# Attention in a macaron block on one Trainium2 core: 32-row score matmuls, and values added chunk by chunk

### What does this kernel compute?

```python
B, S, D = x.shape            # 4, 512, 128
H, hd = 16, 8
qkv = x @ Wqkv.T + bqkv
qkv = qkv.reshape(B, H, S, 3 * hd)      # head h: tokens 32h to 32h+31, 16 rows of each
q, k, v = jnp.split(qkv, 3, axis=-1)
scores = jnp.einsum('bhsd,bhtd->bhst', q, k) * (1.0 / math.sqrt(hd))
attn = jax.nn.softmax(scores, axis=-1)
vals = jnp.einsum('bhst,bhtd->bhsd', attn, v).reshape(B, S, D)
return vals @ Wo.T + bo
```

### Which lines change?

Score matmuls read `q_st` and `k_st` in `stack` directly, with only the 24 or 25 rows of one head as the contraction; `qz`, `kz`, their fills and their semaphores go. One step of `scores` and of the exponentials is one chunk of 128 keys for two heads, where it was two chunks for one head; `prob` is laid out by chunk. `values` adds one chunk for all four heads, in steps 5, 6 and 7 of a turn and step 1 of the next, and every chunk is counted. `max_write` takes its two waits in the other order, and the clearing of 2 x 128 x 2048 elements at the start becomes one of 128 x 1024.

```diff
-        prob = big[:, :].rearrange("p (a b c s) -> p a b c s", a=2, b=NB, c=2)
+        prob = big[:, :].rearrange("p (c b s) -> p c b s", c=NC, b=NB)
...
             def max_write(it, c):
+                sp.wait_ge(a_negm, tile_no(it, c) + 1)
                 if it is not None or c > 0:
                     sp.wait_ge(a_mrow[(c - 1) % 4], quarter_no(it, c - 1) * 64 + 64)
-                sp.wait_ge(a_negm, tile_no(it, c) + 1)
...
-            def fill_qz(it, c, b):
-                n = tile_no(it, c)
-                wait(sp, a_s, n * 16 + NC * b - 12)
-                sp.dma_start(qz[32 * b:32 * b + KROWS, b, :].bitcast(f32), qk_hop[c % 2, 0, 32 * b:32 * b + KROWS, :])\
-                    .then_inc(a_qz[b], 16)
...
-                    pool.memset(qz[:, :, :].bitcast(f32), 0.0)
-                    pool.memset(kz[:, :, :].bitcast(f32), 0.0).then_inc(init_ready, 1)
+                    pool.memset(stack[:, 3072:4096].bitcast(f32), 0.0).then_inc(init_ready, 1)
...
             def exps(it, c, k):
-                n, cp, b = tile_no(it, c), k // NB, k % NB
+                n, ch, pair = tile_no(it, c), k // 2, k % 2
                 act.wait_ge(a_st, n * 8 + k + 1)
-                wait(act, a_pv, n * 2 + cp - 1)
-                act.activation(prob[:, cp, b, :, :].rearrange("p c s -> p (c s)"), ST[k % 2][:, :], ACT.Exp,
+                wait(act, a_pv, n * NC + ch - 3)
+                act.activation(prob[:, ch, 2 * pair:2 * pair + 2, :].rearrange("p b s -> p (b s)"), ST[k % 2][:, :], ACT.Exp,
                                scale=HD ** -0.5).then_inc(a_exp, 1)
-            def fill_kz(it, c, b):
-                n, r = tile_no(it, c), c % 4
-                act.wait_ge(a_stacked[r], quarter_no(it, c) * 16 + 16)
-                wait(act, a_st, n * 8 + b - 3)
-                rows = slice(32 * b, 32 * b + KROWS + 1)
-                act.activation(kz[rows, b, :], k_st(r)[rows, :].bitcast(f32), ACT.Copy).then_inc(a_kz, 1)
...
+            def head(t, b, rows, c=None):
+                t = t[BLK * b:BLK * b + rows, :]
                 return t if c is None else t[:, P * c:P * (c + 1)]
...
-                pe.matmul(SB[u % 2][:, :], qz[:, b, P * ch:P * (ch + 1)], k_st(r), start=True, stop=True).then_inc(a_s, 1)
+                pe.matmul(SB[u % 2][:, :], head(q_st(r), b, KROWS, ch), head(k_st(r), b, KROWS), start=True, stop=True).then_inc(a_s, 1)
...
-                for cc in range(2):
-                    ch = 2 * cp + cc
-                    ins = pe.matmul(ST[k % 2][:, 512 * cc:512 * (cc + 1)], kz[:, b, P * ch:P * (ch + 1)], q_st(r),
-                                    start=True, stop=True)
+                for h in range(2):
+                    b = 2 * pair + h
+                    ins = pe.matmul(ST[k % 2][:, 512 * h:512 * (h + 1)], head(k_st(r), b, KROWS + 1, ch),
+                                    head(q_st(r), b, KROWS + 1), start=True, stop=True)
...
-                    ins = pe.matmul(PVB[32 * b:32 * b + 32, :], v_st[:, c % 4, b, 2 * cp + cc, :], prob[:, cp, b, cc, :],
-                                    start=(cp == 0 and cc == 0), stop=(cp == 1 and cc == 1))
+                    ins = pe.matmul(PVB[32 * b:32 * b + 32, :], v_st[:, c % 4, b, ch, :], prob[:, ch, b, :],
+                                    start=(ch == 0), stop=(ch == NC - 1))
...
-                    if k < 2 and ok(c - 1):
-                        values(it, c - 1, 1, k)
+                    if k == 1 and ok(c - 1):
+                        values(it, c - 1, NC - 1)
...
-                    if k in (5, 7) and ok(c):
-                        values(it, c, 0, (5, 7).index(k))
+                    if k >= 5 and ok(c):
+                        values(it, c, k - 5)
```

More of the change, by code:

```diff
@@ L95, in macaron_kernel @@
         xn_v = sb("xn_v", [P, TILES * D])
-        qz = sb("qz", [P, NB, S], f32r)
-        kz = sb("kz", [P, NB, S], f32r)
         xT_split = sb("xT_split", [P, 512], f32r)
@@ L214, in macaron_kernel @@
         init_ready, zeroed, hop_init = sem("init_ready"), sem("zeroed"), sem("hop_init")
-        a_qz, a_kz, v_ones = [sem(f"a_qz{b}") for b in range(NB)], sem("a_kz"), sem("v_ones")
+        v_ones = sem("v_ones")
         const_ready, pool_step = sem("const_ready"), sem("pool_step")
@@ L319, in sync_program @@
             sp.dma_start(x_tok[0:PADS, :].rearrange("(n p) d -> p n d", p=P),
-                         kz[:, 0:2, :].rearrange("p a (b d) -> p (a b) d", d=D).bitcast(f32)).then_inc(zeroed, 16)
+                         stack[:, 3072:4096].rearrange("p (a d) -> p a d", d=D).bitcast(f32)).then_inc(zeroed, 16)
             publish(sp, 0)
@@ L422, in turn @@
                 ok = lambda n: it is not None or 0 <= n < TILES
-                if ok(c + 2):
-                    fill_qz(it, c + 2, 3)
                 if ok(c + 5):
@@ L436, in turn @@
                     out_write(it, c - 1)
-                if ok(c + 3):
-                    fill_qz(it, c + 3, 0)
-                    fill_qz(it, c + 3, 1)
                 if ok(c - 1):
                     out_read(it, c - 1)
-                if ok(c + 3):
-                    fill_qz(it, c + 3, 2)
             results(None, 0)
@@ L563, in slots_pool @@
             else:
-                pool.wait_ge(a_pv, 2 * TILES)
+                pool.wait_ge(a_pv, NC * TILES)
             ahead = RING - 3
@@ L773, in o_evac @@
                 n = tile_no(it, c)
-                act.wait_ge(a_pv, n * 2 + 2)
+                act.wait_ge(a_pv, n * NC + NC)
                 wait(act, a_ohop, n * 16)
@@ L807, in turn @@
                         exps(it, c, k)
[L808 to L811, removed]
                     if k == 1 and ok(c - 2):
@@ L1046, in v_add @@
                     dve.wait_ge(v_ones, 1)
-                wait(dve, a_pv, n * 2 - 6 if not isinstance(n, int) or n >= 4 else 0)
+                wait(dve, a_pv, n * NC - 3 * NC if not isinstance(n, int) or n >= 4 else 0)
                 dve.tensor_tensor(v_st[:, c % 4, :, :, 0:HD],
@@ L1078, in turn @@
                 if it is None and c == TILES + 1:
-                    dve.wait_ge(a_pv, 2 * TILES)
+                    dve.wait_ge(a_pv, NC * TILES)
                     norm_dve(dve, 1, 0)
@@ L1208, in attention_pe @@
         def attention_pe(pe):
-            def cols(t, b, c=None):
-                t = t[:, b, :]
+            def head(t, b, rows, c=None):
+                t = t[BLK * b:BLK * b + rows, :]
                 return t if c is None else t[:, P * c:P * (c + 1)]
@@ L1216, in scores_for_max, with values @@
                 b, ch = u // NC, u % NC
[L1217 to L1220, removed]
+                if u == 0:
+                    pe.wait_ge(a_stacked[r], quarter_no(it, c) * 16 + 16)
                 wait(pe, a_max, n * 16 + u - 1)
-                pe.matmul(SB[u % 2][:, :], qz[:, b, P * ch:P * (ch + 1)], k_st(r), start=True, stop=True).then_inc(a_s, 1)
+                pe.matmul(SB[u % 2][:, :], head(q_st(r), b, KROWS, ch), head(k_st(r), b, KROWS), start=True, stop=True).then_inc(a_s, 1)
             def scores(it, c, k):
                 n, r = tile_no(it, c), c % 4
-                cp, b = k // NB, k % NB
+                ch, pair = k // 2, k % 2
                 if k == 0:
                     pe.wait_ge(a_mrow[r], quarter_no(it, c) * 64 + 64)
-                if cp == 0:
-                    pe.wait_ge(a_kz, n * NB + b + 1)
                 wait(pe, a_exp, n * 8 + k - 1)
-                for cc in range(2):
-                    ch = 2 * cp + cc
-                    ins = pe.matmul(ST[k % 2][:, 512 * cc:512 * (cc + 1)], kz[:, b, P * ch:P * (ch + 1)], q_st(r),
-                                    start=True, stop=True)
+                for h in range(2):
+                    b = 2 * pair + h
+                    ins = pe.matmul(ST[k % 2][:, 512 * h:512 * (h + 1)], head(k_st(r), b, KROWS + 1, ch),
+                                    head(q_st(r), b, KROWS + 1), start=True, stop=True)
                 ins.then_inc(a_st, 1)
-            def values(it, c, cp, cc):
+            def values(it, c, ch):
                 n = tile_no(it, c)
-                if cc == 0:
-                    pe.wait_ge(a_exp, n * 8 + 4 * cp + 4)
-                if cp == 0 and cc == 0:
+                pe.wait_ge(a_exp, n * 8 + 2 * ch + 2)
+                if ch == 0:
                     pe.wait_ge(a_v, n + 1)
@@ L1250, in values @@
                 for b in range(NB):
-                    ins = pe.matmul(PVB[32 * b:32 * b + 32, :], v_st[:, c % 4, b, 2 * cp + cc, :], prob[:, cp, b, cc, :],
-                                    start=(cp == 0 and cc == 0), stop=(cp == 1 and cc == 1))
-                if cc == 1:
-                    ins.then_inc(a_pv, 1)
+                    ins = pe.matmul(PVB[32 * b:32 * b + 32, :], v_st[:, c % 4, b, ch, :], prob[:, ch, b, :],
+                                    start=(ch == 0), stop=(ch == NC - 1))
+                ins.then_inc(a_pv, 1)
             def max_t(it, c):
```

### What did one profiled run look like?

One profiled execution on the slowest core, in us unless ns is written; L12 is line 12 of the kernel. 1 busy time (PEld: TensorE's weight loads), 2 busy tenths in 40 slices (PEclk: granted clock), 3 DMA queues, 4 the chain that ended last, 5 costly groups with the idle time before them and its releaser, 6 DMA issues.

```text
span 674.1 us, 12777 instructions
## 1 busy us (share of the span) xinstructions
PE 528.2 (78%) x3440; PEld 364.6 (54%) x3441; DVE 451.7 (67%) x979; ACT 359.5 (53%) x675; POOL 307.1 (46%) x658
## 2 busy tenths in 40 slices
PE   0601699999943899999999999998631599999960
PEld 0501588888842454445444544442331488888860
DVE  4699366666632888888888888881338466566645
ACT  1350355555521137888888888889410255555530
POOL 4373588888842112222222233111320478888840
PEclk9999999999985559999999999999855599999995
DMA  8660011111113343544455444410121011111106
GB/s 270 209 196 1 24 44 47 44 46 44 47 37 87 80 89 83 130 116 102 111 114 116 99 105 118 113 37 24 49 81 44 24 37 48 42 44 47 43 32 187
DMA packets 110375, 54.07 MB, mean 80 GB/s; under 512 B 72896, under 2 KB 96832, under 8 KB 110336
## 3 DMA queue, kind: packets, MB, share of 16 engines
q1 hardware_dynamic: 105216, 43.10, 25.3%
q0 software_dynamic: 5120, 10.50, 5.3%
HBM read 30.89 MB, written 22.68 MB: 79 GB/s over the span
## 4 chain that ended last, share of the span: by engine, by line
PE 52%; DVE 21%; issue 8%; POOL 8%; DMA 6%; ACT 3%; SPq 1%; POOLq 0%; DVEq 0%; ACTq 0%
PE S L1223 10%; PE PVB L1251 8%; PE MISC L1203 8%; DVE mx L1057 6%; PE ST L1236 4%; PE ST L1195 4%; POOL big L544 3%; PE S L1187 2%; PE S L1189 2%; PE ST L1189 2%; PE S L1188 2%; PE ST L1187 2%; PE ST L1188 2%; POOL y_tok L554 2%; DMA big<-x_tok,row_now 2%
## 5 line engine op out<-in xcount | busy, mean ns | idle before, releaser
L1057 DVE TENSOR_REDUCE mx<-S 128x1 f32<-128x512 f32 x256 | 170.9, 683 | 34.4 <-PE S L1223 32.6
L731 ACT ACTIVATE big<-ST 128x1024 f32<-128x1024 f32 x128 | 130.4, 1021 | 26.0 <-PE ST L1236 24.2
L1223 PE MATMUL S<-stack,qz 128*128 128x512 f32 x256 | 123.7, 491 | 8.1 <-DVE mx L1057 3.0
L1203 PE MATMUL MISC<-w_exp,stack 128*128 x640 | 95.8, 292 | 2.7 <-DVE big L1006 2.7
L997 DVE TENSOR_TENSOR big<-ST,big 128x512 f32<-128x512 f32 x80 | 55.3, 692 | 61.3 <-ACT big L703 46.1
L1223 PEld LDWEIGHTS S<-stack,qz 128*128 128x128 f32 x256 | 51.9, 204 | 78.5 <-DVE mx L1057 47.5
L544 POOL DMA_INDIRECT big<-x_tok,row_now x80 | 80.3, 1004 | 13.6 <-issue 13.6
L554 POOL DMA_INDIRECT y_tok<-big,row_now x80 | 79.9, 999 | 12.6 <-issue 9.7
L1203 PEld LDWEIGHTS MISC<-w_exp,stack 128*128 128x128 f32 x640 | 81.2, 189 | 3.5 <-issue 3.5
L1236 PE MATMUL ST<-stack,kz 128*128 128x512 f32 x256 | 82.5, 405 | 0.6 <-ACT big L731 0.2
L1000 DVE TENSOR_TENSOR stack<-ST,stack 128x512 fp32r<-128x512 f32 x80 | 55.4, 692 | 25.2 <-ACT stack L707 25.2
(11 more groups left out here) (164 smaller groups left out, 869.6 us busy)
## 6 DMA issues: line engine op xcount, KB each, us to landing
stack<-qk_hop SPq DMA_DIRECT2D x16, 512.0 KB, 4.0
qk_hop<-qk_hl SPq DMA_DIRECT2D x96, 64.0 KB, 2.0
big<-in_w_gate_up SPq DMA_DIRECT2D x8, 512.0 KB, 5.0
x_tok<-xn_v SPq DMA_DIRECT2D x4, 1024.0 KB, 6.8
att_hop<-o_sb SPq DMA_DIRECT2D x16, 256.0 KB, 4.2
qz<-qk_hop SPq DMA_DIRECT2D x64, 48.0 KB
big<-in_w_down SPq DMA_DIRECT2D x8, 256.0 KB, 5.4
yg<-y_tok SPq DMA_DIRECT2D x16, 128.0 KB, 2.2
```

What stands on the lines that cost most here:

```text
L731: act.activation(prob[:, cp, b, :, :].rearrange("p c s -> p (c s)"), ST[k % 2][:, :], ACT.Exp, scale=HD ** -0.5).then_inc(a_exp, 1)
L1057: dve.tensor_reduce(mx[:, c % 2, u:u + 1], SB[u % 2][:, :], X, ALU.max).then_inc(a_max, 1)
L1203: ins = pe.matmul(y_p, src[:, r, P * k:P * (k + 1)], flat[:, ds(w_down + (2048 + 256 * k), 2 * D)], start=(k == 0 and part == 0), stop=(k ...
L1223: pe.matmul(SB[u % 2][:, :], qz[:, b, P * ch:P * (ch + 1)], k_st(r), start=True, stop=True).then_inc(a_s, 1)
```

### What were the times without the change?

| | before |
|---|---|
| time, median of 3 runs | 675.0 us |
| span of the profiled execution | 674.1 us |
| TensorE matmuls busy | 528.2 us (78%) |
| VectorE busy | 451.7 us (67%) |
| ScalarE busy | 359.5 us (53%) |
| GpSimd busy | 307.1 us (46%) |
| chain that ended last | TensorE 52%, VectorE 21%, issue 8%, GpSimd 8%, DMA 6%, ScalarE 3% |
| TensorE granted clock, tenths, 40 slices | 9999999999985559999999999999855599999995 |

### What happened to the run time?

Run time went up by 16.4%.

The changed kernel takes 784.4 us (median of 4 runs, 783.8 to 786.0), where the kernel before took 674.7 us beside it. The ratio is 1.164, with a 95% interval of 1.162 to 1.166: slower by 109.7 us. The profiled execution has a span of 782.5 us.

A forecast was written before the change was run, and what follows sets the result against it. TensorE and VectorE were taken to share the bound of the attention turn. Savings of 5 us (turns), 4 us (ScalarE copies) and 1.5 us (query fills), about 10 us, gave 664.5 us, range 650 to 677 us.

The forecast's parts named there:

- the first of the sum, the turn: Attention stage, one turn per 128-token tile of about 14.9 us: net about 0.4 us less over 13 turns, 5 us.
- The half clock: Attention stage: TensorE, with a quarter of its rows used, is granted half clock throughout; lesser rival, no chance of its own.
- Strips side by side: Four value steps a turn: two score matmuls on different 32-row strips may overlap, 0.2 to 0.3 us less each, about 0.9 us.
- The value block moved from step 0 to step 6: Attention turn: step 6 grows from about 1.3 to about 1.85 us, step 0 had hidden its reciprocal; gives back about 0.5 us.
- The copies on ScalarE: Key copies, four of 0.62 us a tile, go: nothing in full turns, about 2 us in each of the last two, 4 us.
- The query fills: First tile's path: the fills drop out of it, worth 1 to 2 us.
- the shorter clearing: Start of the kernel: the shorter clearing lies off the path.

### Why was the prediction wrong?

It forecast 664.5 us, and 784.4 us was measured. The main cause of the loss is TensorE's clock. In the changed kernel it was granted 0.50, 1.2 GHz, from the start of attention to its last full turn; the kernel before ran its full turns there at 1.00, 2.4 GHz. A turn took 23.23 us instead of 14.92, and from the first of the 16 transposes of row maxima, one a turn, to the last it was 332.0 us instead of 221.8: 110 us more, the whole of the 109.7 us. That the narrow contraction does it is shown from both sides. With only the two score matmuls of the kernel before put on 24 and 25 rows, all else as it was, the clock was 0.50 and the time 799.3 us. With the whole change kept but the contraction over all 128 rows (which sums four heads, and so serves for timing alone), the clock was 1.00 and the time 677.3 us.

The step that failed is the first of the sum, the turn: it was to become 0.4 us shorter, 5 us over 13 turns. It took "the change keeps every matmul's streamed columns" to mean that each matmul keeps its price, and priced the turn from rows at full clock; the clock was a term put at nothing. The turn became 8.31 us longer. The blocks of values, whose own operands are the same in shape, went from 0.99 to 1.87 us. The half clock was named as a way to the other side, but only as a lesser one and without a price; the range ended at 677 us, and slower had a chance of 0.18 for all its causes. The trace of the kernel before had warned of it: in attention's first turns TensorE was recorded busy 13.64 of 15 us (230 to 245 us) and had the half clock, while 13.29 of 15 us (455 to 470 us) went with the full one, so recorded busy time alone didn't set the clock. The change took all but 24 or 25 of the 128 rows from all 32 score matmuls of a tile, and that had a right to a term of its own. An estimate with the prices at half clock that the runs have since shown: four blocks of values at 0.88 us more, 16 and 16 score matmuls at about 0.2 us more, and about 1 us for the small ones give some 11 us a turn, before what the strips save.

Under the section "Why this matters for your kernels" of "TensorE: Matmul & The Clock Gate" the Trainium skill counsels to keep TensorE continuously busy to get the full clock. By that rule the clock would have come up and stayed, and this case's traces don't bear the rule out for strips: the changed kernel shows 292.5 of 300 us recorded busy and the clock at 0.50. The measurement decides.

The other terms, one by one:

- Strips side by side, estimated at 0.2 to 0.3 us in a value step. The mechanism is right, and the size is about right or too small: a row-maximum matmul and a score pair on other strips started in the same moment. In stretches at full clock (seen in the kernel with the values done twice) the score matmuls of a step took 0.66 to 0.89 instead of 1.13 us, 0.2 to 0.5 us less. In the changed kernel, at half clock, they took 1.15 us (372.44 to 373.59 us), so there the overlap only made good what the clock cost these matmuls.
- The value block moved from step 0 to step 6, estimated to cost 0.5 us a turn. Right: with the change kept but the contraction over all rows a turn took 15.53 us, 0.61 more, and the reciprocal, hidden before, was on the chain of waits.
- The copies on ScalarE, worth nothing in full turns and 4 us at the end. Right in kind: in the same kernel the time from the last row maximum to the last values fell from 25.1 to 22.4 us, 2.7 us.
- The query fills, worth 1 to 2 us, and the shorter clearing, said to lie off the path. The first row maximum came 3.8 us sooner (215.0 instead of 218.8 us), but the causes are the other way round. The clearing was on the path: near 18.6 us VectorE writes four normalized tiles while GpSimd clears. They took 3.78 us beside the long clearing and 1.53 us beside the short one, and the same four writes without any clearing beside them took 1.11 us. TensorE then started on the first gathered tokens at 69.9 to 70.3 us in the five kernels with the short clearing, and at 71.8 to 72.4 us in the three with the long one. That is about 2 us. The fills gave less than forecast: from the DMA that brings the first keys and queries into `stack` to the first row maximum it was 5.20 us before and 4.52 us in the kernel with all rows, 0.7 us less. The rest of the 3.8 us is at least in part chance, since two kernels that kept both the fills and the long clearing had their first row maximum at 217.2 and 217.6 us.

With the clock set aside, the sum of these terms was good. For the kernel that has no strips but all the rest they add up to 675.0 + 6.5 - 5.5, about 676 us; it took 677.3. In part this is luck, since the fills were taken too high and the clearing at nothing.

A second cost of the strips had no place in the prediction: going from full rows to a strip and back. With strips in the second pass alone, clock at 1.00, the pair took 0.66 instead of 0.47 us and the next full matmul 0.43 instead of 0.23; the turn became 17.04 us and the kernel 722.3 us, part of which is that the clock rose some 25 us later. The Trainium skill, "TensorEngine Tiling (Array Packing)", section "Tiling Modes", says: "Changing tiling mode (not just tile) drains the TensorE". The trace agrees in that each change costs time, about 0.2 us, the length of one weight load (0.19 us).

What stays open: how the chip weighs rows, columns and pauses in granting the clock. Half of the score matmuls as strips delayed the full clock but didn't prevent it; all of them did, and also lost it within 3 us after the end of a burst of 40 full-row matmuls that had brought it. The pause of 0.9 us in these 3 us is not the cause by itself: with all rows a pause of 0.83 us left the clock at 1.00. One more full-row matmul before each of the 256 maximum strips did not bring it back (975.3 us, clock 0.50), while doubling the value blocks did for much of the time (clock 0.78, 781.6 us), with every rise at or just behind the end of a doubled block. The two differ in how often the form changes as well as in the amount of full-row work, and no run separated them. Changes of form alone don't hold the clock down, since with eight strip pairs a turn between full matmuls, as many changes as in the changed kernel, it stayed at 1.00 once it had risen. What the changed kernel would take at a steady full clock wasn't measured.

### What carries over to other kernels?

A matmul that contracts over 24 of 128 rows brought no gain here that outweighed its cost, and made the matmuls beside it much dearer: ask what share of TensorE's work stays on all rows, and look at the granted clock of each stretch before anything else when the same instructions take longer. Zero-padded operands that look like waste (here 2 x 128 x 2048 elements, 64 small DMAs and 40 us of ScalarE mostly off the path) can be what keeps the full clock. Price a change of clock as a term of the sum, from rows of the same kernel at half clock, when the change alters the form of most matmuls.

### What did the runs show of the hardware that was not expected?

- TensorE recorded busy for 292.5 of 300 us at a granted clock of 0.50, with strips of 24 and 25 rows; the same instruction count on 128 rows ran at 1.00 (57.8 of 60 us busy).
- The full clock, brought by a burst of 10.9 us, was gone within 3 us of strips, one small matmul and one pause of 0.9 us; a pause of 0.83 us among full-row matmuls left it at 1.00.
- With the value blocks doubled, the clock rose 16 times and fell 15 times between 260 and 560 us: up at the end of a doubled block, down in or just behind the steps that hold none.
- More work cost nothing: 256 value matmuls (512 instructions) more, 781.6 us against 784.4, while the mean clock rose from 0.50 to 0.78.
- A change between a full-row matmul and a strip costs about 0.2 us at full clock and 0.29 us at half clock; matmuls on different strips start together.
- Clearing 2 x 128 x 2048 elements on GpSimd held VectorE up beside it: four writes of 128 x 128 took 3.78 us, and 1.11 us without it.
